# Causal attention with heads of 32 rows, made by projection weights with repeated columns instead of copied rows

## The edit

A head now has 32 rows of its own: queries 8 high, 8 high again, 8 low; keys 8 high, 8 low, 8 high; then two maximum rows, in f16. Four heads fill the 128 rows. The repeated rows come out of the projection itself: GpSimd lays the weights' columns out three times per head (during the long cross attention), so sixteen float32 products of 512 columns replace four. ScalarE rounds to f16 and adds 1024 on the maximum rows of the keys; VectorE makes, in one pass over PSUM, `rows * ROWKIND + bank`, which leaves the low part where the row's kind is -1. There are no row DMAs and no memsets of rows. The products of scores have 32 rows each, at row quarter `STRIP * i`. A lot's maxima are two f16 parts in a 128-column tile, turned by TensorE and added by VectorE straight onto the queries.

```diff
+        def head_row_kinds(dve):      # in the first query stage of cross attention
+            rows = ident.rearrange("p (i r) -> p i r", r=STRIP)
+            for k, own in enumerate((Q_LOW, K_LOW, MAX_ROWS)):
+                dve.tensor_reduce(ROWSET[:, k, :], rows[:, :, own], AX.X, ALU.add).then_inc(s_rowset, 1)
...
-        def clear_queries(pool, k):
-            heads = slice(k * HEADS // 2, (k + 1) * HEADS // 2)
-            pool.memset(QS[:, heads, :].bitcast(F32), 0.0).then_inc(s_cq0, 1)
-
-        def ones_in_keys(pool, a):
-            pool.memset(KS[HROWS * a + STRIP:HROWS * (a + 1), :, :].bitcast(F32), TWO_ONES).then_inc(s_ck1, 1)
+        def head_row_weights(pool):
+            pool.memset(HEAD_ROWS, 0.0).then_inc(s_cw0, 1)
+            pool.wait_ge(s_cw0, 1)
+            for k, name in enumerate(("wqc_t", "wkc_t")):
+                to = HEAD_ROWS[:, k, :].rearrange("p (m a r) -> p m a r", a=2, r=STRIP)
+                w = W[name].rearrange("p (a k m) -> p m a k", a=2, k=HD)
+                for r in range(3):
+                    pool.tensor_copy(to[:, :, :, r * HD:(r + 1) * HD], w).then_inc(s_cw, 1)
+            pool.memset(MXP[:, :, :], 0.0).then_inc(s_cmz, 1)
...
-        norm_stage(NAT, NAT, 1e-5, turn=False, gain=R["L0_xattn_gamma"], pool_after=lambda pool: clear_queries(pool, 0))
-        norm_stage(X, XN, 1e-5, pool_after=lambda pool: clear_queries(pool, 1))
-        linear_stage(MIX[:, :], R["L0_ffn_bias"], False, lambda pool: ones_in_keys(pool, 0))
+        norm_stage(NAT, NAT, 1e-5, turn=False, gain=R["L0_xattn_gamma"])
+        norm_stage(X, XN, 1e-5)
+        linear_stage(MIX[:, :], R["L0_ffn_bias"], False)
...
-                for u in range(4):
-                    w = W["wqc_t"] if u < 2 else W["wkc_t"]
-                    pe.matmul(PS[:, u, :], w[:, :], XT[:, (u % 2) * HALF:(u % 2 + 1) * HALF], start=True,
-                              stop=True).then_inc(s_cp, 1)
+                pe.wait_ge(s_cw, 6)
+                for n, (g, side, h) in enumerate(UNITS):
+                    if n >= ROW_BANKS:
+                        pe.wait_ge(s_cl, n - ROW_BANKS + 1)
+                    pe.matmul(unit(n)[1], HEAD_ROWS[:, side, g * P:(g + 1) * P], XT[:, h * HALF:(h + 1) * HALF],
+                              start=True, stop=True).then_inc(s_cp, 1)
...
+                    act.activation(rows, bank, ACT.Identity, bias=ROWKIND[:, 2:3] if side else 0.0).then_inc(s_ch, 1)
...
+                    dve.scalar_tensor_tensor(out=rows, in0=rows, scalar=ROWKIND[:, side:side + 1], in1=bank,
+                                             op0=ALU.mult, op1=ALU.add).then_inc(s_cl, 1)
...
-                    pe.matmul(PS[:, b, 0:width], QS[:, g * HPG + i, t * P:(t + 1) * P],
-                              KS[:, 2 * g + i // 2, c * HALF:c * HALF + width], start=not diagonal, stop=True,
+                    pe.matmul(PS[:, b, 0:width], QS[STRIP * i:STRIP * (i + 1), g, t * P:(t + 1) * P],
+                              KS[STRIP * i:STRIP * (i + 1), g, c * HALF:c * HALF + width], start=not diagonal, stop=True,
                               skip_group_check=True).then_inc(s_c1, 1)
...
-                        mm = pe.matmul(PS[:, b + a, 0:width], KS[:, 2 * g + pair, k * P:(k + 1) * P],
-                                       QS[:, g * HPG + 2 * pair + a, h * HALF + first:(h + 1) * HALF],
+                        rows = slice(STRIP * (b + a), STRIP * (b + a + 1))
+                        mm = pe.matmul(PS[:, b + a, 0:width], KS[rows, g, k * P:(k + 1) * P],
+                                       QS[rows, g, h * HALF + first:(h + 1) * HALF],
                                        start=not diagonal, stop=True, skip_group_check=True)
...
-                        dve.tensor_copy(MP[:, :], PS[0:3 * HPG, BANK[j], :]).then_inc(s_c1m, 1)
+                        g, h = LOT[item[1]]
+                        own = QS[:, g, h * HALF:(h + 1) * HALF]
+                        dve.tensor_tensor(own, PS[:, BANK[j], :], own, ALU.add).then_inc(s_c1m, 1)
...
-                    for i in range(HPG):
-                        row = HROWS * (i % 2) + MAXROW
-                        sp.dma_start(QS[row:row + 3, g * HPG + i, h * HALF:(h + 1) * HALF],
-                                     MP[3 * i:3 * (i + 1), :]).then_inc(s_c1q, 16)
```

More of the change, by code:

```diff
@@ L31 @@
 MASKED = -1.0e30
+Q_LOW, K_LOW, MAX_ROWS = slice(16, 24), slice(8, 16), slice(24, 26)
+MAX_UNIT = 1024.0
 SQ = ["ident", "L0_attn_Wq", "L0_attn_Wk", "L0_attn_Wv", "blocks", "wfb_f", "wfb_r", "L0_attn_Wo", "L0_xattn_Wq",
@@ L612, in decoder_kernel @@
         EXPT, s_expt = sb("EXPT", [P, 1]), sem("exp_table")
+        ROWSET = sb("ROWSET", [P, 3, HPG])
+        ROWSUM = sb("ROWSUM", [P, 3])
+        ROWKIND = sb("ROWKIND", [P, 3])
+        s_rowset, s_rowkind = sem("head_row_sets"), sem("head_row_kinds")
+        def head_row_kinds(dve):
+            rows = ident.rearrange("p (i r) -> p i r", r=STRIP)
+            for k, own in enumerate((Q_LOW, K_LOW, MAX_ROWS)):
+                dve.tensor_reduce(ROWSET[:, k, :], rows[:, :, own], AX.X, ALU.add).then_inc(s_rowset, 1)
+            dve.wait_ge(s_rowset, 3)
+            dve.tensor_reduce(ROWSUM[:, :], ROWSET[:, :, :], AX.X, ALU.add).then_inc(s_rowset, 1)
+            dve.wait_ge(s_rowset, 4)
+            dve.tensor_scalar(ROWKIND[:, 0:1], ROWSUM[:, 0:1], -1.0, None, ALU.mult).then_inc(s_rowkind, 1)
+            dve.tensor_tensor(ROWKIND[:, 1:2], ROWSUM[:, 2:3], ROWSUM[:, 1:2], ALU.subtract).then_inc(s_rowkind, 1)
+            dve.tensor_scalar(ROWKIND[:, 2:3], ROWSUM[:, 2:3], MAX_UNIT, None, ALU.mult).then_inc(s_rowkind, 1)
         xc = {"n": 0}
@@ L645, in _ @@
                 def _(dve):
+                    if n == 0:
+                        head_row_kinds(dve)
                     keep_lots(dve, lots, on_vector=True)
@@ L893, in _ @@
                                           add[:, own, :], ALU.add).then_inc(s_of, 1)
[L901 to L904, removed]
         def work16(at, *shape):
-            v = BIG[:, at:at + shape[0] * shape[1] // 2].bitcast(BF16)
+            v = BIG[:, at:at + shape[0] * shape[1] // 2].bitcast(F16)
             return v.rearrange("p (a b) -> p a b", b=shape[1])
-        QS = work16(0, HEADS, TOKENS)
-        KS = work16(8192, PAIRS_ALL, TOKENS)
+        QS = work16(0, GROUPS, TOKENS)
+        KS = work16(2048, GROUPS, TOKENS)
         VA = work(12288, TT, HEADS, STRIP)
         PB = work(16384, 3 * HPG, HALF).rearrange("p (s i) q -> p s i q", i=HPG)
-        QP = work16(16384, 3, TOKENS)
-        KP = work16(17920, 3, TOKENS)
+        HEAD_ROWS = SQUARES[:, 1:9, :].rearrange("p (w g) d -> p w (g d)", w=2)
         AT3 = work(22528, GROUPS - 1, TOKENS)
         AT = [AT3[:, g, :] for g in range(GROUPS - 1)] + [OT[:, :]]
-        RST = NAT[:, :, :].rearrange("p t d -> p (t d)").rearrange("p (h q) -> p h q", h=2)
         LOTS = 2 * GROUPS
@@ L923, in decoder_kernel @@
         MXL = sb("MXL", [P, HT, HPG])
[L924 to L927, removed]
-        def clear_queries(pool, k):
-            heads = slice(k * HEADS // 2, (k + 1) * HEADS // 2)
-            pool.memset(QS[:, heads, :].bitcast(F32), 0.0).then_inc(s_cq0, 1)
-        def ones_in_keys(pool, a):
-            pool.memset(KS[HROWS * a + STRIP:HROWS * (a + 1), :, :].bitcast(F32), TWO_ONES).then_inc(s_ck1, 1)
+        MXP = sb("MXP", [P, HT, P], F16)
+        s_cv0, s_cw0, s_cw, s_cmz = (sem(n) for n in (
+            "causal_v_set", "head_row_weights_cleared", "head_row_weights", "causal_max_parts_cleared"))
+        def head_row_weights(pool):
[7 more added lines that the diff above has]
+            pool.memset(MXP[:, :, :], 0.0).then_inc(s_cmz, 1)
         def ones_in_values(pool):
@@ L952, in add_biases @@
             pool.tensor_tensor(X[:, :, :], X[:, :, :], over_tokens(R["L0_xattn_beta"]), ALU.add).then_inc(s_pb, 1)
+            head_row_weights(pool)
         query_stage(W["L0_xattn_Wq"][:, :], C["L0_xattn_bq"][:, 0:1], W["xwk_t"][:, :], C["L0_xattn_bk"][:, 0:1],
@@ L957, in decoder_kernel @@
         value_stage(W["L0_xattn_Wv"], NAT, XN, meanwhile=ones_in_values)
-        norm_stage(NAT, NAT, 1e-5, turn=False, gain=R["L0_xattn_gamma"], pool_after=lambda pool: clear_queries(pool, 0))
-        norm_stage(X, XN, 1e-5, pool_after=lambda pool: clear_queries(pool, 1))
-        linear_stage(MIX[:, :], R["L0_ffn_bias"], False, lambda pool: ones_in_keys(pool, 0))
+        norm_stage(NAT, NAT, 1e-5, turn=False, gain=R["L0_xattn_gamma"])
         norm_stage(X, XN, 1e-5)
-        s_cp, s_ch, s_cr1, s_cm, s_cl, s_cv, s_cst, s_cst2 = (sem(n) for n in (
-            "causal_projected", "causal_high", "causal_rest", "causal_middle", "causal_low", "causal_values",
-            "causal_stacked", "causal_keys_high_stacked"))
@@ L970, in decoder_kernel @@
-        with nc.Block() as block:
[L971 to L989, removed]
+        linear_stage(MIX[:, :], R["L0_ffn_bias"], False)
@@ new lines, in decoder_kernel, with unit @@
+        norm_stage(X, XN, 1e-5)
```

(92 more changed lines are left out.)

## What the kernel has to compute

```python
q = jnp.einsum('hkd,bsd->bhsk', q_w, X)
k = jnp.einsum('hkd,bsd->bhsk', k_w, X)
v = jnp.einsum('hkd,bsd->bhsk', v_w, X)
scores = jnp.einsum('bhqk,bhsk->bhqs', q, k) * scale
causal = jnp.tril(jnp.ones((S, S), dtype=bool))
scores = jnp.where(causal, scores, -jnp.inf)
attn = jax.nn.softmax(scores, axis=-1)
attn_out = jnp.einsum('bhqs,bhsk->bhqk', attn, v)
return jnp.einsum('hdv,bhsv->bsd', o_w, attn_out)
```

## The kernel as it stood

| what | value |
|---|---|
| median of 3 runs | 821.7 us (821.42 to 822.7) |
| profiled execution, its own time | 822.61 us |
| span of the profiled execution | 820.8 us |
| PE busy in the span | 655.5 us (80%) |
| DVE busy in the span | 596.3 us (73%) |
| ACT busy in the span | 425.1 us (52%) |
| weight loads of the last projection products (L995), start | 302.94, 303.37, 303.80 us |
| exponentials of 1024 columns (L1205), one | 1025 ns |
| row maxima of 512 columns (L1233), one | 684 ns |
| difference PSUM minus SBUF, 128x512 (L1021), one | 692 ns |
| value products in column quarters, 512 columns (L1166) | 180 records, busy together 24.5 us, 615 ns one |
| first step of pass 2 (L1150) starts | 357.41 us |
| last step of pass 2 ends (last exponential L1205 starts) | 490.0 us |

### Profiler output for the unedited kernel

The page is one execution under the profiler, slowest core; times in us unless marked ns, Lnnn a source line. Parts: engine busy times, 40 slices in busy tenths (PEclk is TensorE's granted clock), DMA queues, the critical chain, the costliest instruction groups (busy, mean ns, idle before and its releaser), DMA issues. The chain is left out here.

```text
span 820.8 us, 14164 instructions
## 1 busy us (share of the span) xinstructions
PE 655.5 (80%) x5411; PEld 503.4 (61%) x5428; DVE 596.3 (73%) x1243; ACT 425.1 (52%) x706; POOL 142.9 (17%) x146
## 2 busy tenths in 40 slices
PE   0776989999999260368999877989999997599894
PEld 0365679999999140233334335879999996366563
DVE  1686488888885751388786515888888884989997
ACT  0444567676765020015566652767767681455561
POOL 1293200000000650010000001000000003636551
PEclk9978899999999665589999997999999997799998
DMA  9000000000000007300000000000000001111100
GB/s 289 4 1 1 1 1 1 2 1 2 1 1 2 0 12 94 48 2 1 2 2 1 2 1 1 2 2 1 2 1 1 1 2 55 52 27 30 48 0 26
DMA packets 11333, 14.85 MB, mean 18 GB/s; under 512 B 1500, under 2 KB 7880, under 8 KB 11272
## 3 DMA queue, kind: packets, MB, share of 16 engines
q1 hardware_dynamic: 10072, 11.86, 5.6%
q10 hardware_dynamic: 720, 1.38, 0.8%
q0 software_dynamic: 480, 0.79, 0.8%
HBM read 10.26 MB, written 0.52 MB: 13 GB/s over the span
## 5 line engine op out<-in xcount | busy, mean ns | idle before, releaser
L721 PE MATMUL PS<-VN,BIG 128*128 128x129 f32 x1600 | 203.3, 276 | 1.4 <-ACT BIG L757 1.4
L721 PEld LDWEIGHTS PS<-VN,BIG 128*128 128x128 f32 x1600 | 190.1, 191 | 5.2 <-ACT BIG L757 3.3
L763 ACT ACTIVATE BIG<-PS 128x512 f32<-128x512 f32 x208 | 122.0, 588 | 66.5 <-PE PS L710 62.9
L784 DVE TENSOR_TENSOR RM<-PS,RM 128x512 f32<-128x512 f32 x192 | 128.4, 679 | 33.2 <-ACT BIG L763 32.8
L1233 DVE TENSOR_REDUCE MXC<-PS 128x1 f32<-128x512 f32 (+3 forms) x192 | 95.2, 550 | 60.1 <-PE PS L1136 56.1
L757 ACT ACTIVATE BIG<-BIG 128x512 f32<-128x512 f32 x208 | 126.4, 618 | 19.7 <-DVE BIG L824 19.3
L824 DVE TENSOR_TENSOR BIG<-BIG,PS 128x512 f32<-128x512 f32 x200 | 131.5, 678 | 0.0
L1205 ACT ACTIVATE BIG<-PS 128x1024 f32<-128x1024 f32 (+3 forms) x96 | 74.7, 811 | 98.8 <-PE PS L1153 98.5
L708 PE MATMUL PS<-QH,CT 128*128 128x256 f16 (+1 forms) x408 | 112.8, 277 | 1.0 <-PEq L619 1.0
L710 PE MATMUL PS<-QH,CT 128*128 128x256 f16 (+1 forms) x408 | 112.8, 276 | 0.0
L709 PE MATMUL PS<-QL,CT 128*128 128x256 f16 (+1 forms) x408 | 112.7, 276 | 0.0
(11 more groups left out here) (219 smaller groups left out, 950.5 us busy)
## 6 DMA issues: line engine op xcount, KB each, us to landing
BIG<-in_L_ffn_W SPq DMA_DIRECT2D x16, 256.0 KB, 3.1
VN<-in_ctx SPq DMA_DIRECT2D x1, 3200.0 KB
BIG<-BIG SPq DMA_DIRECT2D x12, 128.0 KB
SQUARES<-in_squares SPq DMA_DIRECT2D x1, 960.0 KB, 6.0
BIG<-BIG POOLq DMA_DIRECT2D x6, 128.0 KB, 11.1
BIG<-BIG ACTq DMA_DIRECT2D x6, 128.0 KB
ROWS_ALL<-in_rows ACTq DMA_DIRECT2D x1, 576.0 KB, 7.1
X<-in_x SPq DMA_DIRECT2D x1, 512.0 KB, 4.3
```

The source lines that it names most:

```text
L721: mm = pe.matmul(PS[:, OUT_BANK[c % 2], t * QW:t * QW + P + 1], slot(b)[:, k * QW + t * P:k * QW + (t + 1) * P], v, start=(j == 0 and k == ...
L763: act.activation(slot(b), score_bank(b), ACT.Copy).then_inc(s_scc, 1)
L784: dve.tensor_tensor(r, score_bank(b), r, ALU.max).then_inc(s_ring, 1)
```

## Timing with the edit

Run time went up by 5.4%.

The kernel with the change took 865.7 us (median of 4 runs, 864.2 to 869.8) against 821.8 us (4 runs): a ratio of 1.054, interval 1.050 to 1.058. It is slower by 5.4%, where 5% faster was forecast.

A forecast was written before the change was run, and what follows sets the result against it. It took the row stage as bound by DMAs and the attention stage by TensorE. The sum was 821.7 - 23.5 - 3.4 - 14 + 1 = 781.8 us; predicted 782 us, between 771 and 793 us in 8 cases of 10.

The forecast's parts named there:

- The copies and memsets: Ahead of pass 1: row copies replaced by twelve more products save 23.5 us; memsets gone save 3 us plus about 0.4.
- The small operations on the head rows: In a query stage: small VectorE operations added, costing about 1 us.
- The attention stage: Pass 2's paired score products run side by side, 13 us saved, plus 1 us for the first lot's maxima.
- The way to a slower time: Attention stage: quarter-row products run serially, waiting TensorE gets 1.2 GHz, about 830 us; slower by over 0.2%: 0.02.

## Afterwards

### Why the prediction was wrong

The forecast was 782 us: 23.5 us from the row copies, 3.4 us from the memsets, 14 us in the attention stage, less 1 us of small operations. The kernel takes 865.7 us.

**The copies and memsets: right.** Pass 1 was to start some 27 us earlier and starts 27.6 us earlier (342.08 to 314.44 us). The step's parts hold too: sixteen float32 projections were put at 15.7 us and take 15.63 us; the normalization's eight operations fell from 5.32 to 2.35 us with the memset gone from beside them.

**The small operations on the head rows: put at 1 us, not seen.** The cross attention behind them ends at the same time in both traces (the last reciprocal is at 264.66 us before, 264.43 us after).

**The attention stage: wrong, and this is the error.** It was to shrink by 14 us and grows by 76.6, from 149.9 to 226.5 us. The forecast halved pass 2's score products, since two heads in different row quarters run side by side, and took everything else in the stage as it was. They do run side by side: 96 products of 605 ns keep TensorE busy 29.8 us in all. The Trainium skill, "TensorE: Matmul & The Clock Gate", section "The mechanism", describes products in different row groups running at once, and the trace agrees on it. But even where no masks of another height lie between, this overlap buys next to nothing: with masks and scores all of 32 rows the stage takes 141.3 us (clock 0.77), with all of 128 rows, and so without overlap, 142.6 us (clock 0.99). Half of the 14 us, 7.3, comes without any overlap: by so much is the stage of the 128-row kernel shorter than before (149.9 us); why was not tested. Two things were put at nothing, the gaps between products of different heights and the clock.

The first is what lies between these products. Each diagonal tile has a mask product over all 128 rows ahead of the score product over 32. The timeline after, at the full clock, at the start of pass 1:

```profile
314.44 0.22 PE L1113 MATMUL PS<-BF_ALL 128*128 128x128 bf16 x1 [1.24 <-PEq L989]
314.58 0.09 PEld L1115 LDWEIGHTS PS<-BIG 32*128 32x128 f16 x1
314.58 0.22 PE L1115 MATMUL PS<-BIG 32*128 32x128 f16 x1
314.74 0.10 PEld L1113 LDWEIGHTS PS<-BF_ALL 128*128 128x128 bf16 x1
314.74 0.23 PE L1113 MATMUL PS<-BF_ALL 128*128 128x128 bf16 x1
...
314.90 0.09 PEld L1115 LDWEIGHTS PS<-BIG 32*128 32x128 f16 x1
314.90 0.23 PE L1115 MATMUL PS<-BIG 32*128 32x128 f16 x1
```

The same products with all 128 rows in both:

```profile
314.26 0.22 PE L1113 MATMUL PS<-BF_ALL 128*128 128x128 bf16 x1
314.27 0.10 PEld L1115 LDWEIGHTS PS<-BIG 128*128 128x128 f16 x1
314.32 0.22 PE L1115 MATMUL PS<-BIG 128*128 128x128 f16 x1
314.32 0.10 PEld L1113 LDWEIGHTS PS<-BF_ALL 128*128 128x128 bf16 x1
314.38 0.22 PE L1113 MATMUL PS<-BF_ALL 128*128 128x128 bf16 x1
```

Starts lie 0.055 us apart with equal heights and 0.16 us with changing ones. With equal heights the weights of the next product are loaded while the one before streams; with changing heights the load starts only together with its own product. The other way round, with masks of 32 rows and scores of 128, the start of pass 1 shows the same spacing:

```profile
315.02 0.23 PE L1115 MATMUL PS<-BIG 128*128 128x128 f16 x1
315.18 0.09 PEld L1113 LDWEIGHTS PS<-BF_ALL 32*128 32x128 bf16 x1
315.18 0.23 PE L1113 MATMUL PS<-BF_ALL 32*128 32x128 bf16 x1
...
315.34 0.10 PEld L1115 LDWEIGHTS PS<-BIG 128*128 128x128 f16 x1
```

That is 0.32 us for a mask and its product instead of 0.11, 0.21 us more, and pass 1 has 128 such pairs: 27 us, by this estimate. The difference is the same at the low clock, where a mask and a product of 384 columns take 0.65 us instead of 0.43. With each mask in the very quarter of its score there is no gap, and four masks, one per quarter, together last 0.25 us:

```profile
314.39 0.25 PE L1113 MATMUL PS<-BF_ALL 32*128 32x128 bf16 x4 [1.24 <-PEq L989]
...
314.44 0.25 PE L1115 MATMUL PS<-BIG 32*128 32x128 f16 x4
```

The Trainium skill, "TensorE: Matmul & The Clock Gate", section "The mechanism" again, says in its list of what overlaps that a weight load overlaps a running product only when the row groups differ, though further up it also lets a load go ahead into a background weight buffer. The trace shows the overlap for two products of the same 128 rows (0.055 us between starts), so the "only" doesn't hold here, and doesn't show it from 128 to 32 rows (0.16 us); the measurement decides.

The second is the clock. Before, TensorE had 0.95 of it in the stage, and the forecast took that as given. Now it has 0.51, and the value products, whose form is unchanged, take 46.4 us instead of 26.1. These are the measured combinations. All but the first two rows are the changed kernel with other heights, or without the masks; they tell what heights cost, but leave something out: 128-row scores add up four heads, 32-row masks lay down a quarter of the mask:

| rows of a score product | rows of a mask | time, us | stage, us | clock in it | TensorE busy, us |
|---|---|---|---|---|---|
| 128, kernel before | 128 | 821.7 | 149.9 | 0.95 | 132.7 |
| 32, the change | 128 | 865.7 | 226.5 | 0.51 | 220.1 |
| 128 | 128 | 788.2 | 142.6 | 0.99 | 129.5 |
| 128 | 32 | 817.7 | 171.3 | 0.91 | 166.5 |
| 32 | 32 | 784.8 | 141.3 | 0.77 | 116.8 |
| 32 | none | 800.2 | 153.9 | 0.65 | 126.9 |
| 128 in pass 1, 32 in pass 2 | 128 | 794.9 | 151.7 | 0.91 | 140.2 |
| 32 in pass 1, 128 in pass 2 | 128 | 820.8 | 173.5 | 0.84 | 167.2 |

**The main cause of the measured outcome** is the mixture of heights: score products of 32 rows between mask products of 128. Changing nothing but the scores' height back to 128 gives 788.2 us; changing nothing but the masks' height to 32 gives 784.8 us; either takes away the whole 77 to 81 us. Against 128 rows in both, 128-row scores with 32-row masks, which have as many switches of height, cost 29.5 us (817.7 us), and 32 rows in both cost nothing (784.8 us), although the clock is down to 0.77. The remaining 48.0 us of the 77.5 are there only when 32-row scores and switches come together. (The switches between scores and values, whose products take 128 rows, stay in every run with 32-row scores.) The busy times fit this reading, which no run tests by itself: with 32 rows in both, TensorE has room, 116.8 us of work in 141.3 us beside VectorE's 99.2 us, in part since masks too run side by side, and a low clock is paid in part out of that room. The switches fill the room (166.5 of 171.3 us busy at a clock of 0.91), and then the low clock of 0.51 is paid nearly in full. That 32-row scores lower the clock is shown with switches, where they take it from 0.91 to 0.51 at a TensorE busy 97% of the stage in both; without switches it goes from 0.99 to 0.77, but there TensorE also waits more. The switches lower it as well, with 128-row scores from 0.99 to 0.91, mostly by one stretch of some 27 us at 0.50, which is up to 13 us of the 29.5. In the kernel before, too, 32-row scores alone brought 886.8 us, in one run, and 0.50 in most of the stage.

The rival reason, that f16, the sixteen projections or the lost pause bring the clock down, is out: the kernel with all of them and 128-row scores has a clock of 0.99.

**The way to a slower time was named and priced far too low.** It said that quarter products might run one after another and that a TensorE which waits more is granted 1.2 GHz, about 830 us, at 2 in 100. Its own terms gave more: 111 us of work at half the clock can take up to 111 us longer, not the 35 us or so that 830 us allow for. The low clock came, but not as described: the pairs do overlap, and TensorE isn't waiting, it is recorded busy 220 of 226.5 us. The forecast read a stage in which TensorE was busy 111 of 122 us and had nothing from any row on how the clock or the weight loads behave at 32 rows; the only quarter products in the trace, the values, take all 128 rows and a quarter of the columns. A term that rests on a form of product that the trace doesn't hold should have had a wide range, upwards too. The Trainium skill, "TensorE: Matmul & The Clock Gate", section "What's actually happening", says that the gate goes by how busy TensorE has been. By that rule the clock would have stayed up, and the trace doesn't bear it out for 32-row products: 0.50 in stretches recorded busy throughout.

What stays open: what the changed kernel's stage would take with switches and 32 rows at the full clock, since no run had all three throughout (226.5 us at 0.51 are as many clock periods as 115.5 us at the full clock, an estimate of the least, as the gaps don't shrink with the clock); and how the clock depends on height between 32 and 128 rows, which wasn't tried. That the idle array rows are what the clock gate sees is my reading; the runs show only that the height decides.

### What to carry to other kernels

Taking a score product to a quarter of the array's rows is no free halving, even when two then run side by side: look at what lies between them. A product of another height in the middle of the stream cost 0.1 us per switch here, so it pays to give small helper products (masks, transpositions) the same rows as their neighbours; that alone was worth 80.9 us of 865.7. That run laid down only a quarter of each mask, though; the whole mask in 32-row products would take four times as many of them, and what is left of the gain then wasn't tried. With pass 1 alone at all rows the kernel took 794.9 us, 3.2% less than before the change, and that one keeps the whole mask and pass 2's own scores: pass 1 only makes the number that is subtracted ahead of the exponential, which cancels in the softmax as long as the exponentials stay in range. And on a stage bound by TensorE, ask what granted clock it will have after the change, not what it had before: busy time in the record doesn't show it.

### What the runs showed of the hardware that I had not expected

- The granted clock stayed at 0.50 for over 200 us with TensorE recorded busy in 97% of the stage (220.1 of 226.5 us). It fell 2 us after the first mixed products, behind 14 us of 128-row float32 products at 1.00 and 1.2 us without a product.
- A change of height between neighbouring products costs about 0.1 us in either direction, at either clock: 0.16 us between starts instead of 0.055 at 2.4 GHz; at 1.2 GHz a mask and a 384-column product took 0.65 us instead of 0.43.
- GpSimd's memset beside VectorE made eight subtract-and-scale operations take 5.32 us instead of 2.35; in the norm before, eight operations with two input tiles took 2.19 us beside such a memset and 2.18 us after the change without one.
